# Graph aggregation with a mixture-of-experts tail: first node group in plain fp32, a new order on the engines, constants loaded last, x2 split by ScalarE and VectorE, operands padded to 128

### What is the reference?

```python
def _cxin_conv(x, a, eps, W, b):
    ax = a @ x                                  # a is 4096 x 4096, x is 4096 x 128
    h = ax + (1.0 + eps[0]) * ax
    for i in range(3):
        h = relu(h @ W[i].T + b[i])
    return h

x = x + concat(_cxin_conv(layernorm(x), adj, eps1, W1, b1),
               _cxin_conv(x2, adj, eps2, W2, b2)) @ Wm.T + bm
f = layernorm(x)
gates = softmax(f @ gW + gb)                    # 4 experts, the 2 best kept and softmaxed again
x = x + shared_mlp(f) + sum of the 2 kept experts' outputs, weighted
```

### Which lines change?

- `NATIVE`=2: chunks 0 and 1 (group 0) are no longer split. TensorE multiplies them as plain fp32, `z_raw` times `adj_raw`, 8 matmuls in place of 24. Layernorm of group 0 is done half by VectorE, half by ScalarE. `CUT`=4, so chunks 2 and 3 are loaded and split in halves too. `WARM_UP` is 17.
- ScalarE's group: chunk 2g, chunk 2g+1, x2's high part of g+1, layernorm, z_hi.
- VectorE's group: chunk 2g, shift, chunk 2g+1, x2's low part of g+1, moments and eps of g+1, z_lo. GpSimd keeps only the power -0.5.
- TensorE's v=0 products wait for z_hi first and do the products with z_lo last. In the last group the variants alternate chunk by chunk.
- Loads: group 0 as before, then x2 ahead of x in each group and the two chunks together; all constants behind the last chunk, with semaphores of their own. `setup()` is dissolved: scales at the end of VectorE's loop, `first_hi` and `sel` into ScalarE's tail list, the bias rows into GpSimd's tail list (two steps, around the second half's rstd), constant columns by GpSimd memsets at the start.
- `wT`, `sel`, `brow_ext` and `w_ext` are padded from 14 to 128 rows or columns.

```diff
-CUT = 2
-AHEAD = 2
-WARM_UP = 14
+CUT = 4
+NATIVE = 2
+WARM_UP = 17
@@ SCALAR_TAIL, GPSIMD_TAIL
-    (0, "input", 0), (1, "partial", 0), (0, "conv", 0), (0, "conv", 2), (0, "conv", 4), (1, "conv", 0),
-    (1, "conv", 2), (1, "conv", 4), (0, "features", 0), (0, "mlp", 0), (0, "mlp", 1), (0, "exp", 0),
+    (0, "input", 0), (1, "partial", 0), (0, "first", 0), (0, "conv", 0), (0, "conv", 2), (0, "conv", 4), (1, "conv", 0),
+    (1, "conv", 2), (1, "conv", 4), (0, "sel", 0), (0, "features", 0), (0, "mlp", 0), (0, "mlp", 1), (0, "exp", 0),
...
-    (0, "rstd", 0), (1, "rstd", 0),
+    (0, "rstd", 0), (0, "brow", 0), (1, "rstd", 0), (0, "brow", 1),
@@ block.sync
-            for g in range(XG):
+            load_chunk(0)
+            load_chunk(1)
+            load_x2(1)
+            load_x(1)
+            for g in range(1, XG):
                 load_chunk(CPG * g)
...
+                load_chunk(CPG * g + 1)
                 if g + 1 < XG:
                     load_x2(g + 1)
-                if g == XG // 2 - 1:
-                    sp.dma_start(cst[:], consts).then_inc(const_landed, 16)
...
+                    load_x(g + 1)
+            sp.dma_start(bbc[:], bias_bc.partition_broadcast(P)).then_inc(bias_bc_landed, 16)
+            sp.dma_start(bcol[:], bias_cols).then_inc(bias_cols_landed, 16)
             sp.dma_start(w_plain[:], weights).then_inc(weights_landed, 16)
-            sp.dma_start(w_exp2[:], w_exp2_in).then_inc(weights_landed, 16)
             sp.dma_start(x_bias[:], own_x.rearrange("(p t) f -> p (t f)", t=T)).then_inc(own_x_landed, 16)
+            sp.dma_start(cst[:], consts).then_inc(consts_landed, 16)
+            sp.dma_start(w_exp2[:], w_exp2_in).then_inc(w_exp2_landed, 16)
+            sp.dma_start(brow[:], bias_rows).then_inc(brow_landed, 16)
@@ block.gpsimd
-            for g in range(1, XG):
-                split_x2(g)
-                if g + 1 < XG:
-                    inverse_stds(g + 1)
+            inverse_std(0, slice(0, T), var_ready, rstd_ready, 1)
             for g in range(1, XG):
+                inverse_std(g, slice(0, T), var_ready, rstd_ready, g + 1)
+            # then x_bias, first_lo, and the tail list
@@ block.scalar
+            normalise_x(0, range(HALF_T, T), z_act_first)
+            high_x2(1)
             for g in range(1, XG):
                 split_chunk(CPG * g)
-                normalise_x(g, range(T))
-                split_z(g, range(T))
                 split_chunk(CPG * g + 1)
...
+                if g + 1 < XG:
+                    high_x2(g + 1)
+                normalise_x(g, range(T), z_act)
+                split_z(g)
@@ block.vector
             x_moments(0)
...
             x_shift(0)
...
+            normalise(0, rows0, rows0, range(HALF_T), rstd_ready, z_dve_first, 1)
+            split_x2(1)
             x_moments(1)
...
             for g in range(1, XG):
+                split_chunk(CPG * g)
                 x_shift(g)
-                split_chunk(CPG * g)
-                if g + 1 < XG:
-                    x_moments(g + 1)
-                split_z(g, range(T), z_hi_act, g + 1)
                 split_chunk(CPG * g + 1)
                 if g + 1 < XG:
                     split_x2(g + 1)
-                if g == XG - 3:
-                    setup()
+                    x_moments(g + 1)
+                split_z(g)
+            scales()
@@ VectorE's helpers
             def split_x2(g):
-                dve.wait_ge(x2_landed[g], 16)
-                nc.vector.tensor_copy(z_hi[:, 1, node_group(g), :], x2_slot(g)).then_inc(x2_hi_ready, 1)
+                dve.wait_ge(x2_hi_ready, g)
+                nc.vector.tensor_tensor(z_lo[:, 1, node_group(g), :], x2_slot(g),
+                                        z_hi[:, 1, node_group(g), :].bitcast(F32), ALU.subtract
+                                        ).then_inc(x2_lo_ready, 1)
+            def plus_eps(slot, ts, stats_sem, var_sem, k):
+                dve.wait_ge(stats_sem, k)
+                nc.vector.tensor_scalar(var[:, slot, ts], mv[:, slot, ts, 1], LN_EPS, None, ALU.add
+                                        ).then_inc(var_sem, 1)
@@ block.tensor
+            def native(c, v, k):
+                pe.wait_ge(cut_landed[c] if k == 0 else adj_landed[c], 16)
+                return nc.tensor.matmul(agg[v], z_raw[:, v, CW * c + k, :], by_rows(adj_raw[:, c], k),
+                                        start=c == 0 and k == 0, stop=False)
...
+            pe.wait_ge(x2_landed[0], 16)
+            native(0, 1, 0)
+            pe.wait_ge(z_dve_first, 1)
+            native(0, 0, 0)
+            native(0, 1, 1)
+            native(1, 1, 0)
+            native(1, 1, 1)
+            native(0, 0, 1)
+            pe.wait_ge(z_act_first, 1)
+            native(1, 0, 0)
+            native(1, 0, 1)
+
+            for g in range(1, XG - LAST // CPG):
+                nodes = [(c, k) for c in range(CPG * g, CPG * (g + 1)) for k in range(CW)]
+                pe.wait_ge(x2_hi_ready, g)
...
+                pe.wait_ge(z_hi_act, g)
+                for c, k in nodes:
+                    high(agg[0], c, 0, k, everything)
+                    low_adj(agg[0], c, 0, k, everything)
+                pe.wait_ge(z_lo_ready, g)
+                for c, k in nodes:
+                    ins = low_z(agg[0], c, 0, k, everything)
...
-            pe.wait_ge(weights_landed, 32)
-            pe.wait_ge(act_setup, 1)
-            pe.wait_ge(dve_setup, 3)
+            pe.wait_ge(weights_landed, 16)
```

More of the change, by code:

```diff
@@ L429, in relu, with selection @@
+            def selection(_, k):
+                act.wait_ge(consts_landed, 16)
+                nc.scalar.activation(sel[:], cst[:, C_SEL:C_LOWER], ACT.Copy).then_inc(sel_ready, 1)
             def relu(dst, src, bias_col):
@@ L477, in gate_rows @@
                 act.wait_ge(rows_mm[part.half], 1)
-                nc.scalar.activation(wT[:, part.cols], ps(ROWS_BANK, part)[0:WROWS], ACT.Copy
+                nc.scalar.activation(wT[:, part.cols], ps(ROWS_BANK, part), ACT.Copy
                                      ).then_inc(rows_ready[part.half], 1)
-            take(SCALAR_TAIL, {"partial": partial, "input": conv_input, "conv": conv, "features": features,
+            take(SCALAR_TAIL, {"first": first_weights, "sel": selection, "partial": partial, "input": conv_input, "conv": conv, "features": features,
                                "exp": exponential, "mlp": mlp, "rows": gate_rows})
@@ L632, in aggregate_x1 @@
                 bn_aggr(XG, part.tiles).then_inc(half_stats[part.half], 1)
+                plus_eps(XG, part.ts, half_stats[part.half], half_var[part.half], 1)
             def normalise_x1(part, _):
@@ L796, in _ @@
-            for v in (1, 0):
-                for c in range(CHUNKS - LAST, CHUNKS):
-                    if v == 1:
-                        pe.wait_ge(*x2_lo_signal(c // CPG))
-                        pe.wait_ge(adj_lo_ready, ready(c))
-                    else:
-                        pe.wait_ge(z_lo_ready, z_lo_count(c))
+            pe.wait_ge(x2_landed[0], 16)
[4 more added lines that the diff above has]
+            native(1, 1, 0)
@@ L803, in _, with products @@
+            def products(dst, c, v, k, cols, start, stop):
+                high(dst, c, v, k, cols, start)
+                low_z(dst, c, v, k, cols)
+                return low_adj(dst, c, v, k, cols, stop)
+            for c in range(CHUNKS - LAST, CHUNKS):
+                pe.wait_ge(*x2_lo_signal(c // CPG))
+                pe.wait_ge(adj_lo_ready, ready(c))
+                pe.wait_ge(z_lo_ready, z_lo_count(c))
+                for v in (1, 0):
                     for k in range(CW):
-                        ins = aggregate(agg[v][:, halves[0].cols], c, v, k, halves[0].cols, start=False,
-                                        stop=(c == CHUNKS - 1 and k == CW - 1))
@@ L806, in _ @@
-                ins.then_inc(agg_done[v][0], 1)
+                        ins = products(agg[v][:, halves[0].cols], c, v, k, halves[0].cols, False,
+                                       c == CHUNKS - 1 and k == CW - 1)
+                    if c == CHUNKS - 1:
+                        ins.then_inc(agg_done[v][0], 1)
             def last_chunks(part, k):
                 v, tile = k // (LAST * CW), k % (LAST * CW)
-                ins = aggregate(ps(CONV_BANK[v], part), CHUNKS - LAST + tile // CW, v, tile % CW, part.cols,
-                                start=tile == 0, stop=tile == LAST * CW - 1)
+                ins = products(ps(CONV_BANK[v], part), CHUNKS - LAST + tile // CW, v, tile % CW, part.cols,
+                               tile == 0, tile == LAST * CW - 1)
@@ L877, in mlp @@
                 else:
+                    pe.wait_ge(w_exp2_landed, 16)
                     for i in range(2):
```

253 lines of the change are left out of this document (111 added, 142 removed).

### Where does the old version spend its time?

One profiled execution on the slowest core, in us unless ns is written; L12 is line 12 of the kernel. 1 busy time (PEld: TensorE's weight loads), 2 busy tenths in 40 slices (PEclk: granted clock), 3 DMA queues, 4 the chain that ended last, 5 costly groups with the idle time before them and its releaser, 6 DMA issues.

```text
span 90.5 us, 1182 instructions; the slowest of 8 cores (88.4 to 90.6 us)
## 1 busy us (share of the span) xinstructions
PE 74.5 (82%) x372; PEld 55.8 (62%) x372; DVE 59.4 (66%) x192; ACT 48.4 (53%) x93; POOL 31.0 (34%) x35
## 2 busy tenths in 40 slices
PE   4950779274999999959959939999999997999980
PEld 1310358043888888648648638899994693956760
DVE  1450994989989815979899994623556678473330
ACT  6023914496969409846934969505224358593200
POOL 1050006536969750393561267490003030000000
PEclk9999999999999999999999999999999999999997
DMA  1979999999979999999999610000000000000011
GB/s 33 244 124 296 287 331 334 289 357 245 318 187 202 215 345 360 333 290 322 318 344 346 228 50 0 0 7 0 0 0 0 0 0 0 4 0 7 0 58 58
DMA packets 6610, 14.78 MB, mean 163 GB/s; under 512 B 1342, under 2 KB 1996, under 8 KB 6476
## 3 DMA queue, kind: packets, MB, share of 16 engines
q1 hardware_dynamic: 6604, 14.71, 55.1%
HBM read 14.45 MB, written 0.26 MB: 162 GB/s over the span
## 4 chain that ended last, share of the span: by engine, by line
PE 36%; SPq 18%; DMA 18%; DVE 11%; ACT 5%; POOL 4%; issue 4%; POOLq 1%; ACTq 0%
DMA adj_raw<-in_adj_dram 18%; PE banks L765 6%; PE banks L771 5%; PE banks L768 5%; PE banks L913 4%; SPq L299 4%; DVE adj_lo L490 4%; PE banks L816 4%; SPq L288 4%; ACT adj_hi L391 4%; SPq L291 3%; POOL rstd L344 3%; PE banks L880 3%; SPq L317 2%; PE banks L830 2%
## 5 line engine op out<-in xcount | busy, mean ns | idle before, releaser
L765 PE MATMUL banks<-adj_hi,z_hi 128*128 128x512 f32 (+1 forms) x72 | 27.7, 385 | 10.8 <-DVE adj_lo L490 7.2
L771 PE MATMUL banks<-adj_lo,z_hi 128*128 128x512 f32 (+1 forms) x72 | 26.6, 370 | 0.5 <-DVE adj_lo L490 0.5
L768 PE MATMUL banks<-adj_hi,z_lo 128*128 128x512 f32 (+1 forms) x72 | 26.4, 367 | 0.0
L490 DVE TENSOR_TENSOR adj_lo<-adj_raw,adj_hi 128x1024 fp32r<-128x1024 f32 (+1 forms) x18 | 19.7, 1102 | 7.1 <-ACT adj_hi L391 7.0
L765 PEld LDWEIGHTS banks<-adj_hi,z_hi 128*128 128x128 f32 x72 | 13.5, 188 | 15.9 <-DVE adj_lo L490 9.3
L391 ACT ACTIVATE adj_hi<-adj_raw 128x1024 fp32r<-128x1024 f32 (+1 forms) x18 | 16.8, 954 | 8.7 <-DMA adj_raw<-in_adj_dram 8.7
L397 ACT ACTIVATE z_raw<-z_raw,shift,rstd 128x128 f32<-128x128 f32 x30 | 12.5, 486 | 9.2 <-DVE shift L527 9.2
L338 POOL TENSOR_TENSOR var<-mv,eps 128x4 f32<-128x4 f32 (+1 forms) x10 | 4.8, 479 | 36.8 <-DVE mv L502 36.8
L771 PEld LDWEIGHTS banks<-adj_lo,z_hi 128*128 128x128 f32 x72 | 13.5, 188 | 3.6 <-DVE adj_lo L490 1.3
L430 ACT ACTIVATE work<-banks,bcol 128x256 f32<-128x256 f32 x22 | 9.7, 476 | 9.8 <-PE banks L816 6.5
L768 PEld LDWEIGHTS banks<-adj_hi,z_lo 128*128 128x128 f32 x72 | 13.6, 188 | 2.1
(11 more groups left out here) (82 smaller groups left out, 74.4 us busy)
## 6 DMA issues: line engine op xcount, KB each, us to landing
adj_raw<-in_adj_dram SPq DMA_DIRECT2D x14, 512.0 KB, 16.1
z_raw<-in_x_dram SPq DMA_DIRECT2D x16, 256.0 KB, 14.1
w_plain<-in_weights_dram SPq DMA_DIRECT2D x1, 1152.0 KB, 15.6
adj_raw<-in_adj_dram SPq DMA_DIRECT2D x4, 256.0 KB, 6.8
x_bias<-in_own_x_dram SPq DMA_DIRECT2D x1, 256.0 KB, 17.5
out_dram<-y SPq DMA_DIRECT2D x2, 128.0 KB, 1.7
cst<-in_consts_dram SPq DMA_DIRECT2D x1, 201.0 KB
w_exp<-in_w_exp_dram SPq DMA_DIRECT2D x1, 128.0 KB, 17.5
```

Source lines behind the costliest of these rows:

```text
L490: nc.vector.tensor_tensor(adj_lo[:, c, cols], adj_raw[:, c, cols], adj_hi[:, c % SPLIT_RING, cols].bitcast(F32), ALU.subtract).then_inc(ad ...
L765: nc.tensor.matmul(dst, zh, ah, start=start, stop=False)
L768: nc.tensor.matmul(dst, zl, ah, start=False, stop=False)
L771: return nc.tensor.matmul(dst, zh, al, start=False, stop=stop)
```

### How long did it take before?

| | us |
|---|---|
| median of three runs | 92.46 |
| the profiled execution's own time | 92.36 |
| its span, first to last instruction of the slowest core (core 2) | 90.6 |
| spans of all cores | 88.4 to 90.6 |
| TensorE matmul busy, core 2 | 77.7 (86% of the span) |
| VectorE busy | 59.2 |
| ScalarE busy | 48.1 |
| GpSimd busy | 31.2 |
| bytes moved | 14.78 MB, 163 GB/s over the span |

### What did the forecast say?

TensorE was taken to be stopped by ScalarE's waits for chunks and `shift`, from queued constants and `setup()`. 92.36 minus 7.6 (earlier last group) plus 0.3 (tail) plus 1.5 (clock) gave 86.6, stated as 86.5 us; range 84.0 to 91.4.

### Faster or slower?

Faster: a run takes 5.6% less time than it did.

The changed kernel takes **87.2 us** (median of four runs, 86.92 to 87.40) against 92.44 for the kernel before (four runs, 92.01 to 92.61). The ratio is 0.944 with a 95% interval of 0.938 to 0.949. The forecast was 86.5, in a range of 84.0 to 91.4. The profiled execution took 87.4, and its slowest core, core 4, spans 85.6. Spans lie between 83.0 and 85.6, and the 2.6 us between them are part of the result.

A forecast was written before the change was run, and what follows sets the result against it.

The forecast's parts named there:

- Group 0 and the hole at 17.5: TensorE's start: fp32 products of group 0 from 7.8 to 14.7 us, then a wait from 17.5 until z_hi at 19.4.
- No hole from there to 49.5: TensorE through groups 2 to 6: 5.47 us a group, without a wait from 19.4 to about 49.5 us.
- The hollow is the constants', and `setup()` the other loss: Loop: constants queued at 25 to 34 us slow loads to 218 GB/s; with `setup()`, 2.3 us, they explain 4.7 us lost.
- Rival 2: Slow loads at 25 to 34 us come from eight cores contending for memory, not constants; 88.8 us, chance 13%.
- Rival 1: VectorE's loop: GpSimd's power makes VectorE wait about 1.05 us a group, cycle 6.15; 91.4 us, chance 17%.
- The loads, 4.84 us a group: Loop loads arrive at 325 GB/s, one group every 4.84 us, below VectorE's 5.11 and TensorE's 5.47.
- The padding, +0.1: Tail: the padded weight loads cost 0.1 us more.
- The rest of the tail, +0.2: After the last group's start: `first_hi` 0 to 0.1, `sel` 0.25, low weights 0.1, merged eps minus 0.2 us.
- The clock, +1.5 through the hole at 17.5: TensorE's granted clock falls after its wait at 17.5 us: 2.2 us lost, chance two in three, counted as +1.5.
- The sum: Profiled 92.36 us, minus 7.6 for the last group's earlier start, plus 0.3 tail, plus 1.5 clock: 86.6 us.
- Weights, eps, bias rows, `sel`: Weights land at 50 us, needed at 53; eps on VectorE 0.2 us; tail: bias rows 0, `sel` 0.25 us.
- Rival 3: TensorE stays at its lower clock from 7.8 us through groups 0 and 1; slower, 94.3 us, chance 8%.

### Why was the prediction right, and where it was off?

The mechanism, the sign and the size held; three terms were mis-sized and partly offset one another, so that the number came as close as it did is in part luck. On chip B the same kernel took 85.0, 1.5 under the forecast and still in its range.

- **Group 0 and the hole at 17.5**: foreseen 7.8 to 14.7 for the products, a hole until z_hi at 19.4. Measured 7.48 to 14.57 and 19.25. Right.
- **No hole from there to 49.5**: right, 19.25 to 49.45 (core 4 had one of 0.28).
- **The hollow is the constants', and `setup()` the other loss**: right for the hollow. Constants back in the middle cost 2.4 us against the changed kernel's 87.2, which was measured in another round, and an estimated 4.7 against 84.9 (the unpadded version on the same chip less the 1.5 of padding). Moved together with `setup()`, they bring the old kernel 3.7 on its chip, 2.7 against the kernel before on chip B. The share of `setup()` was not measured by itself. Rival 2 (memory contention) falls: 285 GB/s or more where it foretold the same hollow.
- **Rival 1 (VectorE held by GpSimd's power)** falls. GpSimd, then VectorE, in the changed kernel on core 3:

```profile
24.75 1.38 POOL L343 TENSOR_TENSOR rstd<-var,mhalf 128x4 f32<-128x4 f32 x1 [3.97 <-DVE var L536]
```

```profile
24.59 0.68 DVE L547 TENSOR_TENSOR z_lo<-z_raw,z_hi 128x512 fp32r<-128x512 f32 x1
25.19 1.22 DVE L497 TENSOR_TENSOR adj_lo<-adj_raw,adj_hi 128x1024 fp32r<-128x1024 f32 x1
26.32 0.15 DVE L542 SCALAR_TENSOR_TENSOR shift<-mv,rstd 128x4 f32<-128x4 f32 x1
```

The power is 0.37 longer than its 1.01, gets in when z_lo ends and is over at 26.13, before `shift` at 26.32. The `adj_lo` beside it keeps its 1.22. The Trainium skill, page "SBUF — State Buffer", section "Who interferes with whom", has a VectorE instruction with two SBUF inputs and a GpSimd one that reads SBUF exclude each other for the whole instruction; the power's delay fits that, the unchanged `adj_lo` does not.

- **The loads, 4.84 us a group: the step that failed.** It took 325 GB/s from one good stretch. Groups came every 5.3 us on core 3 (20 to 50 us: 304, 318, 306 GB/s), so VectorE went at 5.33 and not 5.11. Its own pace is 5.00; this term too was off, by 0.1. Five cycles at 0.22 are the 1.1 us by which core 3 began the last group later than 50.2; on core 4, 2.3. So z_lo, which the last group waits for, came at 51.1 to 52.4 where the prediction had it at 50.2.
- **The padding, +0.1: wrong in sign.** It was costed as more weight rows to load. It gives back 1.5 us from the last group's start on.
- **The rest of the tail, +0.2**: core 3 needs 31.7, the kernel before with padding 31.3, so +0.4.
- **The clock, +1.5 through the hole at 17.5**: near in size, wrong in place. The 1.5 was a loss of 2.2 with a chance of two in three. Such a loss happened there on cores 2, 5 and 7 and was swallowed. The one that counted came behind the last group's hole on cores 0 and 4, and cost 1.4. That the two numbers agree is luck. There was slack for the first because the loads, not TensorE, were the bound, and for the same reason there was a hole for the second.
- **The sum.** Foreseen for the slowest core: -7.6 + 0.3 + 1.5 = -5.8. Measured: last group 57.80 to 52.54, -5.3; tail -1.1 (padding and the rest); clock +1.4; together -5.0, and 92.36 - 5.0 = 87.4, the profiled execution. The prediction put the last group's start 2.3 too early, the tail 1.4 too long and the clock 0.1 too dear; what was measured lies 0.8 over the 86.6 of its sum.
- **Weights, eps, bias rows, `sel`**: as foreseen. eps has 0.08 from its start to the next instruction where 0.2 was taken, and no wait for a weight or constant shows in the tail.
- **Rival 3 (the lower clock for 15 us)** falls; the longest such stretch was some 3.4 us.

Seen as shares: constants and `setup()` moved to the end are the largest part (2.7 to 3.7 alone), padding 1.0 to 1.8, the new order what is left (the last group from 52.3 to 55.2 with the old order to 50.2 to 51.2 with the new one on chip B). Of plain fp32 and x2's parts no share shows. `CUT`, `WARM_UP` and the pieces of the new order were not tried one by one.

### What carries over to other kernels?

Small constants that nobody needs yet do not belong in the middle of a saturated load queue; put them behind the last load of the loop. When the waits of the compute engines are gone, take the loads' rate from the whole stretch and not from its best window, since they become the bound. And let the first work of a stage be that which needs the operand that is ready first: here that took away the last hole on chip B, shortened it to 1.0 us or less on chip C, and on both no clock loss followed it.

### What the hardware did that was not expected

**Short products of few rows are dear between full ones**: 0.57 us a pair with 14 rows against 0.25 with 128, with equal counts. Nothing in the trace says why. **A hole of about two microseconds may or may not cost the clock.** In the first execution holes of 2.22 and 2.43 did and 2.02 did not; with x2's parts as before 1.85 did (core 3) and 1.95 did not (core 1); with the constants back in the middle 1.79 did (core 4) and 2.58 did not (core 0). **Idle products are not free**: on a core without a hole eight of them pushed the real work back by 1.55 us, and whether they keep the clock in a hole these runs do not show. **A tiny VectorE instruction can stand behind a long GpSimd one.** With x2 not loaded, GpSimd took up `x_bias` at a bad moment on core 3, first GpSimd, then VectorE:

```profile
46.01 1.37 POOL L351 TENSOR_TENSOR x_bias<-x_bias,bbc 128x512 f32<-128x512 f32 x1
```

```profile
46.14 1.25 DVE L541 SCALAR_TENSOR_TENSOR shift<-mv,rstd 128x4 f32<-128x4 f32 x1
```

`shift`, 0.15 us elsewhere, took 1.25, and this core was the slowest at 82.3 against 80.7 to 81.7. It is rival 1's mechanism, at one place and through another instruction; in the changed kernel `x_bias` starts at 51.08 and only delays `scales()`, which nobody waits for then.
